# Three bf16 passes for the second expert products of pairs 2 to 5, with w2 lowered by GpSimd and gelu outputs by VectorE

### What does this kernel compute?

```python
x = x + tanh(g_xattn[0]) * _L0_xattn_ref(_layernorm(x), ctx, Wq, Wkv, Wout, mask)
x = x + tanh(g_ffn[0]) * _L0_ffn_ref(_layernorm(x), W_fc, b_fc, A_fc, B_fc, W_proj, b_proj, A_proj, B_proj)
x = x + tanh(g_xattn[1]) * _L1_xattn_ref(_layernorm(x), ctx, Wq, Wkv)
x = x + tanh(g_ffn[1]) * _L1_ffn_ref(_layernorm(x), gate_query, log_temp, w1, b1, w2, b2)
...
def _L1_ffn_ref(x, gate_query, log_temp, w1, b1, w2, b2):      # E=16, DFF=1024
    affinity = _sinkhorn(einsum('bnd,ed->ben', x, gate_query) / exp(log_temp))
    gates, idx = top_k(affinity, CAP)                            # CAP=64 tokens an expert
    expert_in = take_along_axis(x[:, None, :, :], idx[..., None], axis=2)
    h = gelu(einsum('becd,edf->becf', expert_in, w1) + b1[None, :, None, :])
    expert_out = einsum('becf,efd->becd', h, w2) + b2[None, :, None, :]
    out = zeros_like(x)
    return out.at[arange(b)[:, None, None], idx].add(gates[..., None] * expert_out)
```

### Which lines change?

- For pairs 2, 3, 4 and 5 (experts 4 to 11) the second product takes three bf16 passes, high by high, high by low and low by high, instead of one f32 product. The high parts are the upper halves of the words, as in the first product.
- GpSimd, after its last w1, writes the low parts of w2 of experts 4 to 11, two subtractions of 128x1024 each.
- VectorE writes the low parts of h of these experts, one subtraction of 128x512 each, ahead of YL of the pair before.
- TensorE waits for both before such a second product. Pairs 0, 1, 6 and 7 stay in f32. The signal w1_ready is renamed pool_lowered.

```diff
@@ -133,6 +133,7 @@
         h = c([4, EF, CAP])
+        hb = region[:, 0:4 * EF * CAP].bitcast(BF16).rearrange("p (e f c t) -> p e f c t", e=4, f=EF, t=2)
         YH, YL = c([2, D], BF16), c([2, D], BF16)
@@ -153,6 +154,8 @@
         w2 = [ring[:, s, KT * DFF:].rearrange("p (f d) -> p f d", f=EF) for s in range(SLOTS)]
+        w2b = [ring[:, s, KT * DFF:].bitcast(BF16).rearrange("p (f d t) -> p f d t", f=EF, t=2) for s in range(SLOTS)]
+        LOW2 = (2, 3, 4, 5)
 
@@ -199,7 +202,7 @@
             "affp_ready", "gsl_mm", "gsl_ready", "sel_mm", "sel_ready"))
-        w1_ready, w1_dve, h1_mm, gelu_ready = (signal(n) for n in ("w1_ready", "w1_dve", "h1_mm", "gelu_ready"))
+        pool_lowered, w1_dve, h1_mm, gelu_ready = (signal(n) for n in ("pool_lowered", "w1_dve", "h1_mm", "gelu_ready"))
         y_mm, yh_ready, yl_ready, comb_mm, out_ready = (signal(n) for n in (
@@ -729,13 +732,22 @@
 
+        def lower_second(eng, e):
+
+            s = e % SLOTS
+            eng.wait_ge(ld_w2[s], 16 * (e // SLOTS + 1))
+            for half in range(2):
+                f = slice(half * EF // 2, (half + 1) * EF // 2)
+                last = eng.tensor_tensor(w2b[s][:, f, :, 0], w2[s][:, f, :], w2b[s][:, f, :, 1], ALU.subtract)
+            last.then_inc(pool_lowered, 1)
+
         SPLIT = (0, 2, 5, KT * SLOTS)
             for half in range(SPLIT[0], SPLIT[1]):
-                lower(pool, half, w1_ready)
+                lower(pool, half, pool_lowered)
 
@@ -1102,7 +1114,10 @@
             for half in range(SPLIT[2], SPLIT[3]):
-                lower(pool, half, w1_ready)
+                lower(pool, half, pool_lowered)
+            for r in LOW2:
+                for e in (2 * r, 2 * r + 1):
+                    lower_second(pool, e)
 
@@ -1125,7 +1140,7 @@
                 if e < SLOTS:
-                    pe.wait_ge(w1_ready, KT * (e + 1))
+                    pe.wait_ge(pool_lowered, KT * (e + 1))
                 else:
@@ -1155,12 +1170,24 @@
                     pe.wait_ge(yl_ready, r - 1)
-                for j in range(EF):
-                    for i in range(2):
-                        e = 2 * r + i
-                        last = pe.matmul(bank(4 + r % 2)[CAP * i:CAP * i + CAP, 0:D], h[:, e % 4, j, :],
-                                         w2[e % SLOTS][:, j, :], start=(j == 0), stop=(j == EF - 1),
-                                         tile_position=(0, CAP * i))
+                if r in LOW2:
+                    at = 2 * LOW2.index(r) + 2
+                    pe.wait_ge(pool_lowered, KT * SLOTS + at)
+                    pe.wait_ge(h_low, FT + at)
+                    for j in range(EF):
+                        for t, u in ((1, 1), (1, 0), (0, 1)):
+                            for i in range(2):
+                                e = 2 * r + i
+                                last = pe.matmul(bank(4 + r % 2)[CAP * i:CAP * i + CAP, 0:D], hb[:, e % 4, j, :, t],
+                                                 w2b[e % SLOTS][:, j, :, u], start=(j == 0 and t == u),
+                                                 stop=(j == EF - 1 and t == 0), tile_position=(0, CAP * i))
+                else:
+                    for j in range(EF):
+                        for i in range(2):
+                            e = 2 * r + i
+                            last = pe.matmul(bank(4 + r % 2)[CAP * i:CAP * i + CAP, 0:D], h[:, e % 4, j, :],
+                                             w2[e % SLOTS][:, j, :], start=(j == 0), stop=(j == EF - 1),
+                                             tile_position=(0, CAP * i))
                 last.then_inc(y_mm, 1)
@@ -1239,7 +1266,15 @@
                 dve.tensor_reduce(gsl[q, :], gv[q, :, i, :], AX.X, ALU.add).then_inc(gsl_ready, 1)
+            def gelu_lowered(e):
+
+                dve.wait_ge(gelu_ready, e + 1)
+                dve.tensor_tensor(hb[:, e % 4, :, :, 0], h[:, e % 4, :, :], hb[:, e % 4, :, :, 1], ALU.subtract).then_inc(h_low, 1)
+
             for r in range(PAIRS):
+                if r + 1 in LOW2:
+                    gelu_lowered(2 * r + 2)
+                    gelu_lowered(2 * r + 3)
                 gated_low(r)
```

### What does the profiler show before the change?

The page is one execution under the profiler, slowest core; times in us unless marked ns, Lnnn a source line. Parts: engine busy times, 40 slices in busy tenths (PEclk is TensorE's granted clock), DMA queues, the critical chain, the costliest instruction groups (busy, mean ns, idle before and its releaser), DMA issues.

```text
span 154.8 us, 4084 instructions; the slowest of 8 cores (151.2 to 154.8 us)
## 1 busy us (share of the span) xinstructions
PE 133.1 (86%) x1644; PEld 97.0 (63%) x1644; DVE 79.8 (52%) x237; ACT 73.9 (48%) x271; POOL 60.6 (39%) x56
## 2 busy tenths in 40 slices
PE   6698898895699988899367993999999999999991
PEld 2385453674475666555266883878687777868650
DVE  0427798737586535321698899010011969681022
ACT  3027988997393241540000386348472827456410
POOL 6610750742294599089999996000000000000000
PEclk9999789999999999985558998699999999999998
DMA  4999999999999999999993049967999998000001
GB/s 111 214 316 254 364 181 337 366 337 334 349 330 356 356 332 356 337 347 343 351 337 148 2 108 334 404 246 243 265 301 337 337 320 364 25 4 0 4 0 68
DMA packets 6658, 39.16 MB, mean 253 GB/s; under 512 B 928, under 2 KB 1584, under 8 KB 2160
## 3 DMA queue, kind: packets, MB, share of 16 engines
q1 hardware_dynamic: 6640, 38.91, 76.4%
HBM read 38.64 MB, written 0.26 MB: 251 GB/s over the span
## 4 chain that ended last, share of the span: by engine, by line
PE 58%; DVE 21%; ACT 8%; POOL 5%; DMA 3%; issue 2%; DVEq 0%; SPq 0%
PE ps L1161 19%; PE ps L1145 13%; POOL ring L730 4%; PE ps L351 3%; DMA ring<-attn_w 3%; ACT ring L616 3%; PE ps L468 3%; DVE region L978 3%; PE ps L1171 2%; PE ps L768 2%; DVE m L977 2%; PE ps L413 2%; DVE region L711 2%; PE ps L424 2%; PE ps L1071 2%
## 5 line engine op out<-in xcount | busy, mean ns | idle before, releaser
L730 POOL TENSOR_TENSOR ring<-ring 128x1024 bf16<-128x1024 f32 x20 | 37.2, 1898 | 2.3 <-DVE region L711 2.3
L1268 ACT ACTIVATE region<-ps,small 128x64 f32<-128x64 f32 x128 | 27.3, 364 | 10.2 <-PE ps L1145 10.2
L1161 PE MATMUL ps<-ring,region 128*64 128x256 f32 x256 | 29.2, 382 | 0.0
L1145 PEld LDWEIGHTS ps<-region,ring 128*128 128x128 bf16 x768 | 24.3, 100 | 2.9 <-issue 2.9
L1145 PE MATMUL ps<-region,ring 128*128 128x64 bf16 x768 | 25.4, 196 | 0.1
L1161 PEld LDWEIGHTS ps<-ring,region 128*64 128x64 f32 x256 | 17.8, 137 | 9.6 <-issue 1.1
L1234 DVE SCALAR_TENSOR_TENSOR region<-ps,gsl,region 128x256 bf16<-128x256 f32 x8 | 3.9, 484 | 35.0 <-ACT region L1276 27.9
L351 PE MATMUL ps<-identb 128*128 128x256 bf16 (+1 forms) x127 | 17.6, 283 | 4.0 <-DVE region L978 4.0
L730 DVE TENSOR_TENSOR ring<-ring 128x1024 bf16<-128x1024 f32 x12 | 15.5, 1379 | 0.0
L351 PEld LDWEIGHTS ps<-identb 128*128 128x128 bf16 x127 | 10.3, 112 | 5.9 <-issue 4.6
L616 ACT ACTIVATE ring<-ring,nmax 128x120 f32<-128x120 f32 x32 | 12.2, 384 | 2.2 <-DVE nmax L533 2.0
(11 more groups left out here) (206 smaller groups left out, 208.9 us busy)
## 6 DMA issues: line engine op xcount, KB each, us to landing
ring<-experts SPq DMA_DIRECT2D x32, 1024.0 KB, 24.4
ring<-ffn_w SPq DMA_DIRECT2D x2, 1024.0 KB, 11.7
region<-attn_w SPq DMA_DIRECT2D x1, 1024.0 KB, 14.0
ring<-attn_w SPq DMA_DIRECT2D x2, 376.0 KB, 6.4
ring<-lora_b SPq DMA_DIRECT2D x4, 80.0 KB, 9.0
xs<-x SPq DMA_DIRECT2D x1, 256.0 KB, 3.1
ring<-attn_w SPq DMA_DIRECT2D x1, 256.0 KB, 6.4
out<-xs SPq DMA_DIRECT2D x2, 128.0 KB, 1.8
```

Of the source, the lines that this page charges most:

```text
L730: eng.tensor_tensor(w1b[s][:, k, :, 0], w1[s][:, k, :], w1b[s][:, k, :, 1], ALU.subtract).then_inc(done, 1)
L1145: last = pe.matmul(bank(e % 4)[:, j * CAP:j * CAP + CAP], w1b[s][:, k, j * P:j * P + P, t], xg[:, k, i, e, :], start=(k == 0 and (t, i) == ...
L1161: last = pe.matmul(bank(4 + r % 2)[CAP * i:CAP * i + CAP, 0:D], h[:, e % 4, j, :], w2[e % SLOTS][:, j, :], start=(j == 0), stop=(j == EF - 1),
L1268: last = act.activation(h[:, e % 4, j, :], bank(e % 4)[:, j * CAP:j * CAP + CAP], ACT.Gelu_apprx_tanh, bias=b1T[:, e, j:j + 1])
```

### How fast was the old version?

| | |
|---|---|
| time, median of 3 runs | 156.97 us (155.81 to 157.65) |
| profiled execution, its own time | 156.61 us |
| its span, slowest core (others from 151.2 us) | 154.8 us |
| TensorE matmul busy | 133.1 us (86%) |
| VectorE busy | 79.8 us (52%) |
| ScalarE busy | 73.9 us (48%) |
| GpSimd busy | 60.6 us (39%) |
| mean DMA rate | 253 GB/s |

### Faster or slower?

The kernel now needs 7.4% more time.

| | before | changed |
|---|---|---|
| time, median of 4 runs each | 156.51 us | 168.09 us (166.96 to 169.43) |
| ratio, 95% interval | | 1.074 (1.056 to 1.092) |
| profiled execution, its own time | 156.61 us | 166.96 us |
| its spans by core | 151.2 to 154.8 us | 158.3 to 165.1 us |
| VectorE busy | 79.8 us | 96.0 us |

The account below looks back on a forecast made before the run. TensorE was taken to set the time at 6.94 us a pair; GpSimd's collision with VectorE outweighed the 2.8 us left of a 4 us saving, moving the seventh second product about +6 us, less slack: 162.5 us, range 156.5 to 167 us.

Parts of the forecast that it names:

- where the collision was put: w1 subtractions of experts 10 and 11 on VectorE alternate with GpSimd operations from about 119 us: about 12.5 us for 5.15.
- The forecast of 149 us for the seventh second product: On TensorE, after the delayed pairs, this product starts near 149 us instead of 142.9 us: about +6 us, less some slack.
- the saved pass: In TensorE's changed second products, three passes for four make 3.67 us about 2.7 us; four pairs save about 4 us.
- The step on VectorE's pace: VectorE's added subtractions make its period about 7 us, so most of the 4 us is lost; about 2.8 us remains.
- The strongest way to the other side: VectorE's burst passes in one wait, GpSimd stands back with 8 us to spare: about 154.5 us; faster by over 1% 0.16.

### Why was the prediction wrong, and what the change cost?

The forecast was 162.5 us, with 167 us as the upper end; the time is 168.1 us against 156.5 us. A second product is a pair's product with w2; there are eight, and the third to the sixth are the changed ones. Comparisons of medians below are of executions on different chips, with the kernel before at 156.5 to 157.2 us on each. The direction and the kind of cause (GpSimd and VectorE in each other's way) were right, the place of it was wrong, and a second cost was missing.

**The main cause: GpSimd's lowering of w2, 8.7 us.** With that lowering left out and all else kept, the kernel took 159.4 us instead of 168.1 us; with most of the late loads cut as well, 153.3 against 162.1 us. The larger part, 5.6 us (5.9 us with light loads), arises ahead of the first second product: GpSimd's new operations of 1.9 us begin where its last w1 ended, VectorE is then in the last steps of the routing, and three operations on 128x32 words last 1.8 us each instead of 0.19 us. The first second product starts at 102.5 us, against 96.9 us without the lowering and 96.7 us before (median of the cores). With the lowering held back until the end of the routing it starts at 96.9 us. The rest arises later: with light loads 2.0 us in the changed products, where VectorE's gelu and w1 subtractions met GpSimd's last operations; with the full loads on the way to the first of them, at a lower clock on four cores. That the two totals agree doesn't make them the same sum. The Trainium skill, "SBUF — State Buffer", section "Who interferes with whom", states that a VectorE instruction with two SBUF inputs contends with a GpSimd instruction that reads SBUF, and that one in a two-port mode contends with GpSimd; the one that issues first holds the shared ports for the whole instruction. The trace agrees: subtractions and casts among the routing steps last until a GpSimd operation ends, while an operation with one of its two inputs in PSUM keeps its 0.40 us in the same stretch. One instruction isn't the limit of a wait, though: with w2 lowered and all second products in f32, one VectorE operation waited 27.7 us, through some 14 of GpSimd's.

**The step that failed: where the collision was put.** The prediction let GpSimd collide with VectorE's w1 subtractions from 119 us on, in turns, 12.5 us (its 4 x 3.2 us are 12.8) for 5.15 us, and started the new operations at 95.2 us, next to the very rows of 0.94 and 1.81 us that it quoted, without asking what VectorE had still to do then. What the runs showed in its place: three routing steps of VectorE lasted 1.8 us each instead of 0.19 us, which is 5.6 us at the first second product. The w1 subtractions of the changed kernel came after GpSimd's end on the slowest core and took 5.14 us; on the others the first row of four took 5.1 to 8.1 us, the longest on the core with the shortest span. When the lowering was made to wait for the end of the routing, the two did overlap. On seven cores there were no turns: VectorE's first row of four took 5.3 to 6.6 us and a GpSimd operation lasted up to 8.1 us. On the eighth there were, and the row took 9.7 us. The second product of experts 10 and 11 waited 4.9 to 6.2 us for GpSimd on four cores. That kernel took 165.6 us. The forecast of 149 us for the seventh second product is close to the 150.4 us measured, but by another sum: that is luck.

**The cost that was missing: TensorE's instructions come late.** The prediction costed a three-pass product by its columns: 2.7 us for 3.67 us, 4 us in all, of which VectorE would leave 2.8 us. Its direction is right: with light loads and no w2 lowering, the stretch from the third to the seventh second product took 24.8 us against 27.8 us of the f32 kernel with the same loads, 3.0 us less, and the time was 153.3 against 156.5 us. With the full loads the stretch took 30.6 us and the kernel 159.4 us. Between them lie stops of 0.5 to 2.7 us inside or ahead of the third, fourth and fifth second products, some 125 matmuls and as many weight loads apart, only while the DMA engines are at a share of 1.0. The three-pass product has 48 matmuls where the f32 one has 32 records. What is shown is that stops of this length need both this number of instructions and the loads; the f32 kernel with the full loads has stops of 0.2 to 0.3 us on three cores, with light loads none. The cause that fits is that TensorE's instructions come in blocks through the same busy DMA engines: the profile's instruction queue has 13 packets of 16 KB, each stop ends 2.2 to 3.4 us behind one of them, and they are 6.3 to 8.1 us apart under the loads, where 125 matmuls take an estimated 5.2 us. No run shows that these packets are TensorE's instructions, or what fills the 2.2 us, so that step is argued. The stops cost 6.0 us together with the half clock behind them on three cores, nearly twice what the saved pass gave.

**The sum.** The saved pass -3.19 us (153.30 against 156.49, both with light loads), late instructions +6.05 us (159.35 against 153.30), GpSimd's lowering +8.74 us (168.09 against 159.35): 11.6 us. These are differences along a chain of medians, so they must add up, but for the 0.02 us between the kernel before with light loads and with full ones. What isn't given by the sum is that each cost comes out the same with the other present or absent (8.7 and 8.8 us; 6.0 and 6.0 us). The 8.7 us contain what the lower clock costs in the changed kernel.

**The step on VectorE's pace.** The prediction had VectorE's 7 us a pair take part of the saving, and kept 2.8 of 4 us without a sum for it: a pair that VectorE paces at 7 us saves nothing against the 6.94 us before. With light loads and no w2 lowering a pair took 6.2 us, at TensorE's pace: VectorE's rows of four w1 subtractions followed each other at 6.7 us, but there are only three of them, and the slack ahead of the first paid for the lag. So that limit didn't bind there. With the lowering in and light loads it did, behind the collision: the last two of the four changed pairs took 6.4 to 6.7 us on most cores. The saving was smaller for another reason: 0.75 us a pair (6.94 to 6.2 us), not the 1.0 us taken from the columns. That the forecast's 2.8 us is near the 3.0 us measured is luck, as the two errors cancel.

**The strongest way to the other side** was GpSimd standing back for VectorE's row, at 154.5 us. It did stand back, on seven cores of the run where the two overlapped, but it had no 8 us to spare: it ended at 143.2 us on the slowest core, and TensorE waited for it. In the changed kernel the routing steps and the late instructions cost first.

**The clock.** On four cores of the changed kernel's profiled execution the granted clock is 0.81 from about 108 us to the end. There the last two second products and what follows take 10.6 us instead of 9.0 us. A core with the full clock has a span of 163.8 us beside the slowest one's 165.1 us, so in this execution it set at most the last 1.3 us. In the other three executions the slowest core had a mean clock of 0.85 to 0.86, and in one of them all eight cores were at 0.85 to 0.88; what the clock adds to the median of 168.1 us is not shown. The Trainium skill, "TensorE: Matmul & The Clock Gate", section "Seeing it yourself", tells of a current limit that takes a whole die to 13/16 (0.81) of the clock when three of its cores run dense matmuls. The level agrees; the whole die doesn't, as cores 2 and 3 stood at 1.00 while 0 and 1 were at 0.81. No core in the profiled execution of any other kernel here held that level through the pairs. The kernel before isn't free of it: an execution of 166.2 us had all four cores of a die at a mean clock of 0.81 to 0.82, one of 165.6 us two cores at 0.83. What brings it on stays open.

### What carries over to other kernels?

Before work is given to an idle GpSimd, list what VectorE does with SBUF operands in that whole stretch, the smallest operations first: a step of 0.19 us on the critical path pays a full GpSimd operation of 1.9 us each time, and a long back-to-back row on either engine can keep the other out for many operations. Splitting a TensorE product into more and shorter instructions is costed by columns only where its instructions arrive in time; look for "issue" stops at even distances while the loads keep the DMA engines full. And cut two suspected costs in all four combinations: here the totals added (8.7 and 8.8 us, 6.0 and 6.0 us), though the milestones put parts of them in different places.

### What did the hardware show that was not expected?

- A VectorE operation on 16x256 words lasted 27.74 us while some 14 GpSimd operations of 1.9 us went by, and in another kernel a GpSimd operation lasted 8.10 us through VectorE's subtractions. Neither engine is sure of the next turn. The first wait is most of what made its execution one of 178.7 us; the four executions of that kernel lie between 162.8 and 179.0 us.
- TensorE stopped for up to 2.65 us in the middle of a product that waits for nothing, every 125 matmuls or so, with the DMA share at 1.0, each time 2.2 to 3.4 us behind a packet of the instruction queue; with a share of 0.1 or less the same product ran through.
- Two cores of a die were granted 0.81 of the clock for over 50 us while the other two had 1.00 for most of that time.
